# The self term of a propagation step: the first forty tiles in one block, the others ten chunks ahead

**Trace summary.** The page is one execution under the profiler, slowest core; times in us unless marked ns, Lnnn a source line. Parts: engine busy times, 40 slices in busy tenths (PEclk is TensorE's granted clock), DMA queues, the critical chain, the costliest instruction groups (busy, mean ns, idle before and its releaser), DMA issues.

```text
span 4529.5 us, 55381 instructions
## 1 busy us (share of the span) xinstructions
PE 2605.6 (58%) x13618; PEld 2214.7 (49%) x13618; DVE 2642.3 (58%) x9616; ACT 1709.6 (38%) x4065; POOL 3126.4 (69%) x2507
## 2 busy tenths in 40 slices
PE   4786245667878537384663736547385664737500
PEld 4564134645756436273563636546274553736500
DVE  5675543443424676666675766757667675766730
ACT  1456553432346543243333334243243333324210
POOL 7777762766754147867866877867867866877867
PEclk9776566577779767576665757667565665656655
DMA  4332331222221122322323232232322323232231
GB/s 107 85 84 57 96 84 47 59 55 58 53 54 44 50 70 64 92 55 64 93 54 97 59 83 70 58 91 62 92 55 68 89 63 88 59 88 64 58 93 28
DMA packets 225504, 315.48 MB, mean 70 GB/s; under 512 B 162994, under 2 KB 177898, under 8 KB 224686
## 3 DMA queue, kind: packets, MB, share of 16 engines
q0 software_dynamic: 153760, 112.63, 12.4%
q1 hardware_dynamic: 65265, 160.86, 12.0%
q10 hardware_dynamic: 6160, 38.40, 3.2%
HBM read 143.70 MB, written 164.60 MB: 68 GB/s over the span
## 4 chain that ended last, share of the span: by engine, by line
POOL 29%; issue 11%; PE 9%; DMA 7%; DVE 5%; ACT 1%; DVEq 1%; ACTq 1%; SPq 0%; POOLq 0%
POOL M L595 26%; DMA M<-tab,sidx 3%; PE PS L907 3%; DMA LX<-in_x 3%; PE PA L992 2%; POOL out L618 2%; PE PB L926 2%; PE PT L917 1%; DVE bst L1224 1%; ACT LH L636 1%; DVEq L1735 1%; DMA HB<-HD 1%; DVE LH L1498 0%; ACTq L380 0%; DMA tab<-HD 0%
## 5 line engine op out<-in xcount | busy, mean ns | idle before, releaser
L595 POOL DMA_INDIRECT M<-tab,sidx x2000 | 2488.6, 1244 | 1187.5 <-issue 1093.9
L907 PE MATMUL PS<-M,EQ 125*125 125x96 f32 x4200 | 938.1, 364 | 1116.1 <-DMA M<-tab,sidx 1019.5
L907 PEld LDWEIGHTS PS<-M,EQ 125*125 125x125 f32 x4200 | 850.4, 275 | 1250.2 <-issue 965.2
L636 ACT ACTIVATE LH<-LX,lnv 125x96 f32<-125x96 f32 x1200 | 447.4, 455 | 739.2 <-DVE lnv L1210 739.1
L926 PEld LDWEIGHTS PB<-W,UT 97*125 97x125 f32 x3202 | 531.9, 244 | 133.5 <-issue 96.5
L926 PE MATMUL PB<-W,UT 97*125 97x96 f32 x3202 | 545.6, 328 | 74.6 <-DVE UT L1245 40.0
L1744 DVE TENSOR_TENSOR HD<-PS,HD 125x384 f32<-125x384 f32 x400 | 221.8, 554 | 422.8 <-PE PS L907 421.1
L992 PE MATMUL PA<-HT,W 96*96 96x250 f32 x1200 | 456.0, 482 | 0.2 <-ACT HT L740 0.2
L917 PE MATMUL PT<-ident,LH 125*96 125x125 f32 x1480 | 308.6, 349 | 224.9 <-ACT LH L636 128.6
L1224 DVE BATCH_NORM_STATS2 bst<-LX 125x6 f32<-125x96 f32 x1620 | 350.4, 251 | 112.5 <-DMA LX<-in_x 103.8
L772 ACT ACTIVATE UT<-PA,W 96x500 f32<-96x500 f32 x352 | 235.9, 670 | 459.5 <-PE PA L992 348.4
(11 more groups left out here) (198 smaller groups left out, 4052.7 us busy)
## 6 DMA issues: line engine op xcount, KB each, us to landing
tab<-HD SPq DMA_DIRECT2D x84, 840.0 KB
M<-tab,sidx POOLq DMA_INDIRECT x2000, 3.2
LX<-in_x ACTq DMA_DIRECT2D x20, 840.0 KB
out<-LH ACTq DMA_DIRECT2D x20, 840.0 KB
tab<-LX SPq DMA_DIRECT2D x17, 840.0 KB
tab<-HD SPq DMA_DIRECT2D x21, 672.0 KB
tab<-LH SPq DMA_DIRECT2D x14, 840.0 KB
tab<-HD SPq DMA_DIRECT2D x84, 97.5 KB
```

The costliest lines, as they stand in the source:

```text
L595: gp.indirect_dma_start(M[:, t % SLOTS, 0:F], None, table, bass.IndirectOffsetOnAxis(sidx[:, t:t + 1], 0)).then_inc(s_g[c % NC], 16)
L636: last = A.activation(H[:, k, :], X[:, k, :], func, bias=lnv[:, slot, 1, k:k + 1], scale=lnv[:, slot, 0, k:k + 1])
L907: last = PE.matmul(PS[unit(rnd, ch) % 2][0:P, k * F:(k + 1) * F], EQ[:, t, :], M[:, t % SLOTS, 0:F], start=True, stop=True)
```

**Timings so far.**

| | before |
|---|---|
| time, median of 3 runs | 4524.27 us (4516.19 to 4527.06) |
| profiled execution, its own time | 4531.43 us |
| its span | 4529.5 us |
| busy: PE, DVE, ACT, POOL | 58%, 58%, 38%, 69% of the span |
| mean granted clock of TensorE | 0.664 |
| chain that ended last | POOL 29%, issue 11%, PE 9%, DMA 7%, DVE 5% |

**Task.**

```python
    def _L3_gnn_ref(x, edge_index):
        K = 16
        ALPHA = 0.1
        ...
        norm = (deg_inv_sqrt[row] * deg_inv_sqrt[col])[:, None]
        h = x
        for _ in range(K):
            h_neighbors = jax.ops.segment_sum(norm * h[row], col, num_segments=N)
            h = (1.0 - ALPHA) * h_neighbors + ALPHA * x
        return h
...
    x = x + _L0_gnn_ref(...)   # GCN
    x = x + _L1_gnn_ref(...)   # SAGE
    x = x + _L2_gnn_ref(...)   # gated messages
    h = jnp.maximum(_layernorm(x, axis=-1), 0.0)
    x = x + _L3_gnn_ref(h, edge_index)
```

**Modification.** A group of 20 tiles (five chunks) gets its self term with two instructions of 125 x 1920 elements in place of ten of 125 x 384. At the head of a step two such groups are done; the eleventh chunk follows there, and the chunks behind it come ten chunks ahead of their sums in place of five. The wait for the stores of a group is the same as before, ahead of its first use.

```diff
--- before.py
+++ after.py
@@ -1730,10 +1730,19 @@
                         dve.wait_ge(s_hb[b], turn.at(s_tb[0], GROUP * 32, 32 * (5 + i)))
                     if ch == DC:
                         dve.wait_ge(s_tbb, turn.at(s_tbb, GROUP * 16, 16 * (5 + i)))
-                    at = span(ch)
-                    V.tensor_tensor(HD[:, at, :], HD[:, at, :], sized(asc[:, at], n_tiles(ch)), ALU.mult)
+                    self_term(span(ch), n_tiles(ch), 1)
+
+                def rest_group(i, b):
+
+                    dve.wait_ge(s_tb[b], turn.at(s_tb[0], GROUP * 32, 32 * (5 + i)))
+                    dve.wait_ge(s_hb[b], turn.at(s_tb[0], GROUP * 32, 32 * (5 + i)))
+                    self_term(slice(*GROUPS[b]), GROUPS[b][1] - GROUPS[b][0], NC)
+
+                def self_term(at, n, done):
+
+                    V.tensor_tensor(HD[:, at, :], HD[:, at, :], sized(asc[:, at], n), ALU.mult)
                     dve.drain()
-                    V.tensor_tensor(HD[:, at, :], HD[:, at, :], XD[:, at, :], ALU.add).then_inc(s_self, 1)
+                    V.tensor_tensor(HD[:, at, :], HD[:, at, :], XD[:, at, :], ALU.add).then_inc(s_self, done)
 
                 def arrive(i, ch):
 
@@ -1752,10 +1761,10 @@
                     for u in range(summed, n):
                         i, t = u // TICKS, u % TICKS
                         if t == 0:
-                            for ch in range(NC):
-                                rest(i, ch)
-                        if t % CH == 0 and t // CH + NC < UN:
-                            rest(i, t // CH + NC)
+                            for b in range(2):
+                                rest_group(i, b)
+                        if t % CH == 0 and t // CH + 2 * NC < UN:
+                            rest(i, t // CH + 2 * NC)
                         if t % CH == CH - 1:
                             arrive(i, t // CH)
                     summed = max(n, summed)
```

**After the run.** New time over old: 1.0066, so slower.

The changed kernel takes 4558.27 us (median of 5 runs, 4552.36 to 4566.88) against 4524.27 us before (now five runs, up to 4536.37 us, with the same median). The medians differ by 34.0 us; the ratio on record is 1.0066, interval 1.0047 to 1.0086, which is some 30 us. It is slower.

A forecast was written before the change was run, and what follows sets the result against it. GpSimd's gathers were taken to bound the loop of sixteen steps. With gathers unchanged and most of the longer head block absorbed, 8 us off the gaps between steps gave 4516 us, against 4524.27 us before; range 4485 to 4546 us.

The forecast's parts named there:

- GpSimd sets the pace, its gathers without a hole but for the gaps between steps: Loop of sixteen steps: a hundred gathers take about 155 us a step; GpSimd idles only between steps, 15.36 and 12.83 us.
- VectorE has room, and the longer head block is absorbed: Step's head: block grows from 6.6 to about 9.8 us, mostly absorbed by a 7.01 us VectorE wait for TensorE.
- Four instructions of 2.15 us each in place of some 11.0 us a step: Self term on VectorE: four instructions of 1920 elements, 8.7 us in all, replace ten chunks of about 1.1 us each.
- Some 37 us of VectorE's work saved: VectorE in the loop: some 2.3 us saved a step, 37 us over sixteen, hardly any of it on the path.
- A lighter VectorE takes some 8 us from the gaps: Gaps between steps: less VectorE work mid-step may take up to 1 us from some, 0 to 15 us, taken as 8.
- the hundred gathers don't change: GpSimd within a step: the hundred gathers keep their time, about 155 us, so no growth was counted.
- the strongest way to a slower kernel: Gathers beside the head block: long instructions hold GpSimd 2 us more a step, giving 4556 us; slower by over 0.3%: 0.18.

**Why the prediction was wrong.**

**The main cause.** A VectorE instruction that reads two SBUF operands holds each gather that GpSimd begins under it until it ends, and GpSimd's gathers set the pace of the loop. The change put four such instructions of 2.15 us at the head of each step, right where the gathers begin, in place of twenty of 0.55 us. The 1600 gathers of the loop took 35.8 us longer (1998.2 to 2034.0 us), gaps between steps and pauses between gathers gave back 7.5 us, and the loop became 28.3 us longer. The profiled execution as a whole became 27.4 us longer.

**What shows it.** With the new order kept and the instructions cut back to 125 x 384, the time was that of before (ratio 1.0004). With one group of 20 tiles a step done by two long instructions, and the order of before, the kernel lost half (ratio 1.0032 against 1.0066); with the same elements in two instructions of twice the length it lost more than twice as much (1.0157). So length counts, not order. What the instruction reads counts as well. The following is worked out from the trace of the changed kernel, for some of its lines: the gathers that began at least 0.05 us after a VectorE instruction did and had at least 0.05 us of it left when they had run for 0.13 us (1.21 less 1.08). "Left" is what was left of it then.

```
instruction                               gathers  over 1.26 us  mean beyond 1.21  instruction left
L1753 HD<-PS,HD    125x384   (one PSUM)      58        1               5 ns            247 ns
L1245 UT<-PA,W,TE   96x500   (one PSUM)      30        0              -1 ns            552 ns
L1498 LH<-LX,lnv   125x96    (one SBUF)      42        0              -2 ns            111 ns
L1242 TE<-TE        96x500   (one SBUF)      13       13             159 ns            156 ns
L1743 HD<-HD,asc   125x384   (two SBUF)      40       40             200 ns            198 ns
L1745 HD<-HD,XD    125x384   (two SBUF)      56       56             183 ns            180 ns
L1743 HD<-HD,asc   125x1920  (two SBUF)      30       30             834 ns            832 ns
L1745 HD<-HD,XD    125x1920  (two SBUF)      32       32             741 ns            738 ns
```

Under the self-term instructions, which read two SBUF operands, short or long, a gather grows by just what the instruction has left. Under an addition of the same shape that takes one of its tensors from PSUM (line 1753) it does not grow, but for one gather in 58. Line 1242 is the exception with one SBUF operand: it runs faster by the element (0.42 us for 500 where nothing delays it; line 1753 needs 0.55 us for 384). Of the PSUM kind, one pair in the changed kernel's timelines of VectorE and of GpSimd: line 1245 runs from 1975.89 to 1976.62, the gather begins 0.05 us after that start, and takes 1.21 us.

```profile
1975.89 0.73 DVE L1245 SCALAR_TENSOR_TENSOR UT<-PA,W,TE 96x500 f32<-96x500 f32 x1
```

```profile
1975.94 1.21 POOL L595 DMA_INDIRECT M<-tab,sidx  x1 [0.30 <-issue]
```

This agrees with the Trainium skill, page "SBUF — State Buffer", section "Who interferes with whom": VectorE's second port pair is GpSimd's only one, and a VectorE instruction with two SBUF inputs contends with a GpSimd instruction that reads SBUF (a gather's rows name its indices, `sidx`, which lie there), while one with at most one SBUF input, outside the two-port modes, does not. The same section says that tensor_scalar can enter such a mode; where four tensor_scalar instructions at the double rate stood in the place of the long ones (4610.69 us for the kernel), a gather took 4.23 us.

**Point by point.** *GpSimd sets the pace, its gathers without a hole but for the gaps between steps*: right, and for that reason a held gather counted. *VectorE has room, and the longer head block is absorbed*: right; a wait of 6.54 us stands behind the block in the boundary where it was 7.01 us before, and with a block of 12.1 us of short instructions the kernel took the time of before. *Four instructions of 2.15 us each in place of some 11.0 us a step*: right (2152 and 2158 ns; the short pairs begin 1.10 us apart, 11.0 us for ten, and the four long ones took 8.6 us in one step). *Some 37 us of VectorE's work saved*: too much; its busy time fell by 24.1 us (2642.3 to 2618.2), and its wait for the sums grew by 33.3 us (421.1 to 454.4 in the whole execution), so the saving became waiting. *A lighter VectorE takes some 8 us from the gaps*: the fifteen gaps became 5.7 us shorter between the two traces, but with one group done by long instructions they were 3.2 us longer than before, so it isn't shown that the change shortened them.

**The step that failed** is "the hundred gathers don't change": the sum put their growth at nothing, and it measured 35.8 us. They were taken as a fixed 155 us a step, though a gather of 2.65 us beside the head block stood in the trace before, and the mean of 1249 ns lay above the undisturbed 1210 ns: the kernel before already lost 62.2 us over 1600 gathers in this way. The hold was named as the strongest way to a slower kernel, at 2 us a step and 4556 us, with a chance of 0.18 for any slower kernel. It came to 2.2 us a step (35.8 / 16) and 4558.27 us. The size was about right, though the 2 us had no working behind them, so that is in part luck; what was wrong was to leave the hold out of the sum and to make it the unlikely case. The rows that would have priced it lay in the trace of the kernel before: of the gathers that began well inside a short self-term instruction (as in the table above), all 159 grew, by 196 ns on average, where 192 ns of the instruction were left. One of them, in the kernel before, on VectorE and on GpSimd:

```profile
2654.01 0.56 DVE L1736 TENSOR_TENSOR HD<-HD,XD 125x384 f32<-125x384 f32 x1
```

```profile
2654.22 1.43 POOL L595 DMA_INDIRECT M<-tab,sidx  x1 [0.30 <-issue]
```

The instruction ends at 2654.57, the gather at 2655.65, 1.08 us later. The gather of 2.65 us, which had begun under line 1256 (two SBUF operands too), came out 1.09 us after a self-term instruction.

**What to carry to other kernels.**

Where GpSimd's gathers set the pace, count a VectorE instruction with two SBUF operands as a stretch in which a gather that begins there does not get on, and keep it short: here four of 2.15 us a step cost GpSimd 35.8 us over the loop and saved VectorE, which had time to spare, 24.1 us of its busy time. Before merging instructions on one engine, look at what the merged instruction does to the engine that sets the pace. A mean above the undisturbed duration (1249 against 1210 ns) on the engine that sets the pace is worth asking about before the idle time of the others.

**What the runs showed of the hardware.**

A gather held by a two-operand instruction ends 1.08 us after it. The tensor_scalar with one SBUF operand, at the double rate (2.19 us for 3840 elements, where two operands take 2.15 us for 1920), holds in a second way. The gather of 2345.12 ran through the end of one such instruction (2346.77) and ended at 2349.35, 0.34 us after the end of the next (2349.01); with no further one behind, six gathers ended 1.07 us after. And six gathers that began 0.18 to 0.47 us ahead of such an instruction were held until 0.34 us after its end, which a two-operand instruction does not do. The same place in two kernels, first with a two-operand instruction of 3840 elements, then with the tensor_scalar:

```profile
2873.34 1.21 POOL L595 DMA_INDIRECT M<-tab,sidx  x1 [0.30 <-issue]
...
2873.53 4.16 DVE L1744 TENSOR_TENSOR HD<-HD,asc 125x3840 f32<-125x3840 f32 x1
```

```profile
2865.97 2.69 POOL L595 DMA_INDIRECT M<-tab,sidx  x1 [0.30 <-issue]
...
2866.15 2.16 DVE L1745 TENSOR_SCALAR HD<-HD 125x3840 f32<-125x3840 f32 x1
```

That fits a gather which needs something of VectorE's twice, once some 0.13 us after its start and once later, with the double-rate instructions blocking both and the two-operand ones only the first; what the two needs are is not shown. It can also be VectorE that waits: where a gather had begun 0.67 and 0.68 us ahead of a tensor_scalar, it took its 1.21 us, and the instruction took 2.50 and 2.49 us.

Where instructions with two SBUF operands follow each other without a pause, a gather mostly gets in between: in the changed kernel 61 of 66 that began well inside such an instruction came out with its end. Five did not, nor did that of 2659.55, which began under the five of line 1256, ending at 2660.65, and came out only behind the long instruction after them (2662.71).
